# A layer of attention and ternary FFN on one core: work moved between engines and along their instruction orders

**Profiler page.** One profiled execution on the slowest core, in us unless ns is written; L12 is line 12 of the kernel. 1 busy time (PEld: TensorE's weight loads), 2 busy tenths in 40 slices (PEclk: granted clock), 3 DMA queues, 4 the chain that ended last, 5 costly groups with the idle time before them and its releaser, 6 DMA issues.

```text
span 123.4 us, 3959 instructions
## 1 busy us (share of the span) xinstructions
PE 109.7 (89%) x1467; PEld 76.6 (62%) x1467; DVE 112.6 (91%) x429; ACT 93.0 (75%) x214; POOL 86.5 (70%) x145
## 2 busy tenths in 40 slices
PE   4998999999999999969998989999498969699770
PEld 1255548949678495755874858594467657474760
DVE  2899999899799997999989999899999998999992
ACT  4675584979979799796699878959477959599600
POOL 2276979489697896884997579798989187903340
PEclk9999999999999999999999999999999999999999
DMA  4894000000000000000000000000202022020204
GB/s 123 278 341 173 3 0 5 0 0 3 5 3 0 0 5 0 0 3 0 5 0 0 0 5 0 0 5 3 88 5 85 5 85 84 6 85 8 90 14 156
DMA packets 3186, 5.16 MB, mean 42 GB/s; under 512 B 480, under 2 KB 1120, under 8 KB 3168
## 3 DMA queue, kind: packets, MB, share of 16 engines
q1 hardware_dynamic: 2880, 4.79, 11.1%
q10 hardware_dynamic: 288, 0.13, 0.4%
HBM read 2.82 MB, written 2.10 MB: 40 GB/s over the span
## 4 chain that ended last, share of the span: by engine, by line
DVE 35%; ACT 16%; POOL 15%; PE 15%; issue 13%; DMA 3%; SPq 1%; DVEq 0%; POOLq 0%
ACT prob L376 11%; DVE psQ L731 8%; POOL xn L502 6%; DVE h_both L782 5%; POOL root L490 4%; POOL rms L523 3%; DVE v_lo L758 3%; DMA x<-in_x 3%; DVE x L809 3%; DVE bn L676 3%; ACT xT_hi L361 2%; DVE xT_lo L707 2%; DVE xn L701 2%; ACT p_hi L382 2%; PE psT L1014 2%
## 5 line engine op out<-in xcount | busy, mean ns | idle before, releaser
L502 POOL TENSOR_SCALAR xn<-x,nmean,rstd 128x128 f32<-128x128 f32 x56 | 25.3, 465 | 7.8 <-DVE rstd L775 7.2
L376 ACT ACTIVATE prob<-psS,nbias,scl 128x512 f32<-128x512 f32 x32 | 24.7, 778 | 1.3 <-DVE nbias L736 1.2
L508 POOL TENSOR_TENSOR p_lo<-prob,p_hi 128x512 f16<-128x512 f32 x18 | 20.8, 1157 | 6.9 <-ACT p_hi L382 6.8
L731 DVE TENSOR_REDUCE psQ<-psS 128x1 f32<-128x512 f32 x32 | 21.0, 687 | 0.3 <-PE psS L1071 0.3
L782 DVE SCALAR_TENSOR_TENSOR h_both<-h_both,psS 128x512 f16<-128x512 f16 x32 | 20.5, 679 | 0.1
L395 ACT ACTIVATE psS<-psS 128x512 f32<-128x512 f32 x32 | 17.8, 591 | 0.6 <-PE psS L1123 0.4
L402 ACT ACTIVATE h_both<-psS 128x512 f16<-128x512 f32 x32 | 17.6, 619 | 0.0
L1014 PE MATMUL psT<-ident,xn 128*128 128x128 f32 x60 | 9.4, 279 | 5.9 <-POOL xn L502 4.7
L490 POOL TENSOR_TENSOR root<-mv,p_half 128x8 f32<-128x8 f32 x8 | 13.2, 1646 | 0.7
L1086 PE MATMUL psO<-v_hi,p_hi 128*128 128x128 f16 x72 | 13.3, 219 | 0.0
L1087 PE MATMUL psO<-v_lo,p_hi 128*128 128x128 f16 x72 | 13.3, 219 | 0.0
(11 more groups left out here) (173 smaller groups left out, 319.8 us busy)
## 6 DMA issues: line engine op xcount, KB each, us to landing
x<-in_x SPq DMA_DIRECT2D x7, 256.0 KB, 5.3
out<-x SPq DMA_DIRECT2D x7, 256.0 KB, 2.0
ffn_w<-in_w_up_t SPq DMA_DIRECT2D x1, 256.0 KB, 4.1
ffn_w<-in_w_down_t SPq DMA_DIRECT2D x1, 256.0 KB, 4.3
out<-x SPq DMA_DIRECT2D x2, 128.0 KB, 1.7
w_nat<-in_w SPq DMA_DIRECT2D x1, 192.0 KB, 2.7
x<-in_x ACTq DMA_DIRECT2D x1, 128.0 KB, 2.7
x<-in_x SPq DMA_DIRECT2D x1, 128.0 KB, 2.5
```

The source lines that it names most:

```text
L376: nc.scalar.activation(prob[:, s % 2, j, :], psS[j][:, :], ACT.Exp, bias=nbias[:, j:j + 1], scale=scl[:, EXP_SCALE:EXP_SCALE + 1], accum_o ...
L502: last = nc.gpsimd.tensor_scalar(xn[:, n % 2, t * D:(t + 1) * D], x[:, n % GROUPS, t * D:(t + 1) * D], nmean[:, u, t:t + 1], rstd[:, u, t: ...
L508: nc.gpsimd.tensor_tensor(p_lo[:, s % 2, j, :], prob[:, s % 2, j, :], p_hi[:, s % 2, j, :], ALU.subtract).then_inc(plo_pool, 1)
L731: nc.vector.tensor_reduce(nmax[:, j:j + 1], psS[j][:, :], AX.X, ALU.max, negate=True).then_inc(max_done, 1)
```

**Timings so far.**

- measured time: 125.58 us
- span of the profiled execution: 123.4 us
- TensorE matmuls busy: 109.7 us (89%)
- VectorE busy: 112.6 us (91%)
- ScalarE busy: 93.0 us (75%)
- GpSimd busy: 86.5 us (70%)
- chain that ended last: VectorE 35%, ScalarE 16%, GpSimd 15%, TensorE 15%, issue 13%

**Reference program.**

```python
def layer(x, W, b, w_up, w_down):          # x (8, 512, 128)
    x = x + attention(layernorm(x), W, b)
    return x + ffn(layernorm(x), w_up, w_down)

def attention(x, W, b):
    q, k, v = split(einsum('bsd,fd->bsf', x, W) + b, 3)
    a = einsum('bik,bjk->bij', q, k) / 128
    a = softmax(a, axis=1)                 # over the queries i
    return einsum('bij,bjk->bik', a, v)

def ffn(x, w_up, w_down):
    return ternary_linear(gelu(ternary_linear(x, w_up)), w_down)

def ternary_linear(x, w):
    alpha = mean(abs(w))
    w_t = sign(w) * (abs(w) > 0.5 * alpha)
    rms = sqrt(sum(x * x, -1)) / sqrt(x.shape[-1])
    return einsum('bsd,fd->bsf', x / (rms + 1e-8), w_t)
```

**Patch.** Of the four tiles of norm 7, two stay on VectorE and two go to GpSimd. In the list of VectorE, the sums of the roots and their reciprocals stand earlier: for the norm of group 1 of the FFN at the head of the last attention step, and for later ones at the end of the step before. In the last attention step VectorE also takes the low part of the values between the first and the second maximum. The sums of the absolute FFN weights are taken later on ScalarE, added up by TensorE behind the transposes of norm 2 and in another bank, and their thresholds are taken in the second attention step; GpSimd's two comparisons with them go to the second and the eighth step. The first key matmuls wait for each operand by itself, the scores of group 0 are called tile by tile, and the statistics of groups 1 and 2 are taken in two calls of two tiles.

```diff
--- before.py
+++ after.py
@@ -253,7 +253,7 @@
                 return range(0, 2)
             if n == 1:
                 return range(0, 2)
-            return range(0, TILES) if n == A_END - 1 else range(0)
+            return range(0, 2) if n == A_END - 1 else range(0)
 
         def splits(s):
 
@@ -403,7 +403,6 @@
 
             row_sums()
             augment_weights()
-            weight_sums()
             key_query_head()
             first_x_head(0)
             first_x_head(1)
@@ -411,6 +410,7 @@
             first_kq_head(0)
             first_kq_head(1)
             x_head(1)
+            weight_sums()
             kq_head(1)
             exp(0, 0)
             exp(0, 1)
@@ -425,12 +425,15 @@
                     p_head(s, 0)
                     exp(s, 2)
                     exp(s, 3)
-                    p_head(s, 1)
                     if s < A_END - 2:
+                        p_head(s, 1)
                         x_head(s + 2)
-                    v_head(s)
-                    p_head(s, 2)
-                    if s == A_END - 2:
+                        v_head(s)
+                        p_head(s, 2)
+                    else:
+                        p_head(s, 1)
+                        v_head(s)
+                        p_head(s, 2)
                         x_head(s + 2)
                     continue
                 if s + 1 < A_END:
@@ -509,6 +512,7 @@
                                         ALU.subtract).then_inc(plo_pool, 1)
 
             def compare_below(m):
+                pool.wait_ge(thresholds_ready, 1)
                 nc.gpsimd.tensor_scalar(t_lt[:, m, :], ffn_w[:, m, :], scl[:, NT_UP + m:NT_UP + m + 1], None,
                                         ALU.is_lt).then_inc(below_ready, 1)
 
@@ -532,10 +536,6 @@
             apply_norm(1)
             roots(2)
             apply_norm(2)
-            pool.wait_ge(thresholds_ready, 1)
-            compare_below(0)
-            pool.wait_ge(thresholds_ready, 1)
-            compare_below(1)
             for s in range(A_END):
                 if s >= 1:
                     if s >= 2:
@@ -547,6 +547,10 @@
                         p_rest(s - 1, 2)
                     if pool_tiles(s + 2):
                         apply_norm(s + 2)
+                    if s == 1:
+                        compare_below(0)
+                    if s == A_END - 1:
+                        compare_below(1)
                     if s + 3 >= A_END:
                         roots(s + 3)
             apply_norm(A_END + 2)
@@ -569,10 +573,10 @@
 
         @block.vector
         def _(dve):
-            def first_stats(tiles):
-                dve.wait_ge(x_loaded[0] if 0 in tiles else x0_rest_loaded, 16)
+            def first_stats(n, tiles):
+                dve.wait_ge(x0_rest_loaded if n == 0 and 0 not in tiles else x_loaded[n], 16)
                 for t in tiles:
-                    last = nc.vector.bn_stats(bn[:, 0, t, :], x[:, 0, t * D:(t + 1) * D])
+                    last = nc.vector.bn_stats(bn[:, n, t, :], x[:, n, t * D:(t + 1) * D])
                 if TILES - 1 in tiles:
                     last.then_inc(bn_done, 1)
 
@@ -710,8 +714,8 @@
 
             def thresholds():
                 dve.wait_ge(wsum_total, 1)
-                nc.vector.tensor_scalar(scl[:, T_UP:T_DN + 1], psQ[:, 0:2], 0.5 / (F * D), None, ALU.mult)
-                nc.vector.tensor_scalar(scl[:, NT_UP:NT_DN + 1], psQ[:, 0:2], -0.5 / (F * D), None,
+                nc.vector.tensor_scalar(scl[:, T_UP:T_DN + 1], psO[:, 0, 0:2], 0.5 / (F * D), None, ALU.mult)
+                nc.vector.tensor_scalar(scl[:, NT_UP:NT_DN + 1], psO[:, 0, 0:2], -0.5 / (F * D), None,
                                         ALU.mult).then_inc(thresholds_ready, 1)
 
             def ternary(m):
@@ -847,15 +851,16 @@
             nc.vector.memset(part[:, :], 0.0)
             nc.vector.memset(ones[:, :], 1.0)
             nc.vector.memset(big[:, :], 1.0).then_inc(consts, 1)
-            first_stats((0, 1))
-            first_stats((2, 3))
+            first_stats(0, (0, 1))
+            first_stats(0, (2, 3))
             bias_shares()
             combine_stats(0)
             weight_maxima()
             shifted_variance(0)
             weight_shifts()
             with_biases()
-            token_stats(1)
+            first_stats(1, (0, 1))
+            first_stats(1, (2, 3))
             column_maxima()
             maxima_diagonal()
             apply_norm(0)
@@ -866,7 +871,8 @@
             exp_scale()
             out_scale()
             key_scale()
-            token_stats(2)
+            first_stats(2, (0, 1))
+            first_stats(2, (2, 3))
             value_scale()
             first_x_rest(0)
             key_query_rest()
@@ -876,7 +882,6 @@
             first_kq_rest(0)
             first_kq_rest(1)
             value_weight_rest()
-            thresholds()
             x_rest(1)
             maximum(0, 0)
             maximum(0, 1)
@@ -890,6 +895,7 @@
             combine_stats(3)
             divide_values(0)
             maximum(1, 0)
+            thresholds()
             maximum(1, 1)
             exp_bias(1, 0)
             maximum(1, 2)
@@ -925,17 +931,17 @@
                     if s <= 3:
                         combine_stats(s + 3)
                     continue
+                reciprocal_sums(s - 1)
                 add_attention(s - 2)
-                reciprocal_sums(s - 1)
+                norm_reciprocal(s + 2)
                 maximum(s, 0)
+                v_rest(s - 1)
                 maximum(s, 1)
                 exp_bias(s, 0)
-                v_rest(s - 1)
                 maximum(s, 2)
                 maximum(s, 3)
                 exp_bias(s, 1)
                 x_rest(s + 1)
-                norm_reciprocal(s + 2)
                 ternary(0)
                 combine_stats(s + 3)
                 token_stats(s + 4)
@@ -962,13 +968,14 @@
             h_rest(A_END + 1, 2)
             combine_stats(A_END + 5)
             h_rest(A_END + 1, 3)
+            norm_reciprocal(A_END + 4)
             add_attention(A_END - 1)
             rms_reciprocal(A_END)
             add_ffn(A_END)
             for s in range(A_END + 2, B_END - 1):
                 x_rest(s + 1)
-                if s + 2 < B_END:
-                    norm_reciprocal(s + 2)
+                if s == B_END - 3:
+                    norm_reciprocal(B_END - 1)
                 h_rest(s, 0)
                 if s == A_END + 4:
                     combine_stats(A_END + 7)
@@ -980,6 +987,8 @@
                 h_rest(s, 3)
                 if s == A_END + 3:
                     token_stats(A_END + 7)
+                if s + 3 < B_END - 1:
+                    norm_reciprocal(s + 3)
                 rms_reciprocal(s - 1)
                 add_ffn(s - 1)
             h_rest(B_END - 1, 0)
@@ -1026,9 +1035,12 @@
                 last.then_inc((t_half, t_done)[h], 1)
 
             def first_keys(h):
+                pe.wait_ge(mhi_ready, 1)
+                pe.wait_ge((xhi_half, xhi_ready)[h], 1)
+                nc.tensor.matmul(first_k[h], m_hi[:, :], xT_hi[:, 0, halves[h]], start=True, stop=False)
                 pe.wait_ge((xlo_half, xlo_ready)[h], 1)
-                nc.tensor.matmul(first_k[h], m_hi[:, :], xT_hi[:, 0, halves[h]], start=True, stop=False)
                 nc.tensor.matmul(first_k[h], m_hi[:, :], xT_lo[:, 0, halves[h]], start=False, stop=False)
+                pe.wait_ge(m_split, 1)
                 nc.tensor.matmul(first_k[h], m_lo[:, :], xT_hi[:, 0, halves[h]], start=False,
                                  stop=True).then_inc((k_half, k_done)[h], 1)
 
@@ -1192,23 +1204,28 @@
             first_transposes(0)
             first_transposes(1)
             keep_warm(4)
-            pe.wait_ge(m_split, 1)
             first_keys(0)
             first_keys(1)
-            pe.wait_ge(wsum_ready, 1)
-            nc.tensor.matmul(psQ[:, 0:2], ones[:, :], wsum[:, :], start=True, stop=True).then_inc(wsum_total, 1)
             transposes(1)
-            scores(0, (0, 1))
+            scores(0, (0,))
+            scores(0, (1,))
             project_keys(1)
-            scores(0, (2, 3))
+            scores(0, (2,))
+            scores(0, (3,))
             project_values(0)
             transposes(2)
+
+            pe.wait_ge(kqlo_ready, 2)
+            pe.wait_ge(wsum_ready, 1)
+            nc.tensor.matmul(psO[:, 0, 0:2], ones[:, :], wsum[:, :], start=True, stop=True).then_inc(wsum_total, 1)
             for s in range(1, A_END):
                 scores(s)
                 if s + 1 < A_END:
                     project_keys(s + 1)
                 project_values(s)
                 if s == 1:
+
+                    pe.wait_ge(thresholds_ready, 1)
                     weigh_whole(0, range(TILES))
                 else:
                     weigh_values(s - 1)
```

**Estimate beforehand.** VectorE, 91% busy over the span, was taken to set the pace, so VectorE time removed or gaps closed count. 0.9 + 0.3 + 0.3 - 0.1 = 1.4 us gave 124.2 us, range 123.3 to 125.1 us.

**Effect.** Faster: a run takes 1.3% less time than it did.

The changed kernel takes 124.02 us (123.6 to 124.33), the kernel before 125.62 us on the same chip; the ratio is 0.9874 with a 95% interval of 0.9834 to 0.9914. The span of the profiled execution fell from 123.4 to 121.9 us.

What follows compares the result with a forecast made beforehand.

Steps and rivals of the forecast that it cites:

- norm 7 shared with GpSimd: Group 7's normalization: two of four operations go to GpSimd, sparing VectorE 1.0 us; transposes start 0.8 to 0.9 us earlier; 0.9 us gained.
- The last attention step: Norm 9's sum at the head starts normalization about 2 us earlier, a comparison follows, ScalarE loses up to 0.4 us; net 0.3 us.
- The sums of the roots in the FFN: FFN steps: earlier sums end GpSimd's 2.84 us wait and close VectorE gaps of 0.48 and 0.32 us; 0.3 us gained.
- The head: First steps: almost nothing moves; thresholds cost VectorE about 0.2 us in the second step, against some 0.1 us from earlier key matmuls.
- The strongest way to the other side: Last-step exponentials held back by v_lo's 0.86 us, plus threshold and comparison in filled steps, cost 1.5 us together, giving 125.7 us.

**Why the prediction was right, and which of its steps were not.**

The forecast was 124.2 us in a range of 123.3 to 125.1 us, and 124.02 us was measured. The direction, the size and the main place were right. Each of the three gains was off in size, one of them by its whole amount, and the reason given for the largest was incomplete. The terms of the forecast, 0.9, 0.3 and 0.3 us less 0.1 us, were 1.20, -0.11 and 0.54 us less 0.14 us in the traces. So it is partly luck that 1.4 us and 1.49 us agree so well.

Lengths from the traces are taken here between the starts of one VectorE instruction that comes once in each step, the low part of the transposed tokens.

**Main cause: norm 7 shared with GpSimd, forecast 0.9 us, worth 1.2 us in the traces, of which 0.92 us is a stall of VectorE that went away.** The prediction took half of the 2.02 us for four tiles on VectorE, and counted 1.0 us of work spared. That step failed: a tile takes 0.34 us, and one of the four took 1.25 us because it stood still while GpSimd ran a subtraction (54.04 to 55.19 us; the slow tile 54.02 to 55.28 us). What the share took away was above all that overlap. With the share as the only change, the kernel took 124.53 us against 125.46 us. With no work moved, and the subtraction only held back until VectorE had done its four tiles, it took 124.4 us against 125.25 us, and the stretch from group 6 to group 7 was 0.92 us shorter, of the 1.21 us that the share gives. With the share, and the two spared tiles taken a second time on VectorE into an unused buffer, that stretch was 0.92 us shorter too. So 0.92 us is the stall and 0.29 us the work. The two tiles fill 0.51 us of VectorE's list, but some 0.2 us of it came back as a wait: GpSimd, with two tiles more, ends its next roots at 55.16 us, and VectorE's sum of them starts at 55.19 us, 0.99 us after the statistics ahead of it, against 0.78 us where all four tiles stay on VectorE without the stall.

The prediction also had the transposes start 0.8 to 0.9 us earlier, with ScalarE behind them, and TensorE's wait of 1.15 us for the last tile did end. This was not what counted: the transposes started 5.93 us into the stretch with the two tiles taken twice and 6.32 us into it with the subtraction held back, and it took 7.95 us in both. The Trainium skill, page "SBUF — State Buffer", section "Who interferes with whom", has the rule: VectorE's tensor_scalar can use a second pair of SBUF ports, which it shares with GpSimd, and whichever of the two instructions comes second is blocked until the first is done. The trace agrees for the subtraction, 1.25 us in place of 0.34 us and an end 0.09 us after GpSimd's, but it can't confirm which came second, as VectorE's record starts first by 0.02 us. For every GpSimd instruction it does not hold here: the tiles at 53.52 and 53.77 us ran while GpSimd took roots of 128x8 elements (52.44 to 54.15 us) and still took 0.34 us each, and the measurement decides.

**The last attention step, forecast 0.3 us, brought nothing: the stretch from attention group 7 to the FFN's group 2 became 0.11 us longer.** The prediction took the sum for GpSimd's norm 9 at the head of the step and let a comparison follow that norm. The step that failed was to net GpSimd's lead (2 us earlier, 1.57 us spent on the comparison) into time. In the kernel before VectorE waited only 0.17 us for GpSimd's next roots, so a lead of GpSimd had almost no gap to close. Against it VectorE waited 0.64 us for the last exponential, where it had waited 0.26 us for TensorE, and its ternary weights took 1.10 us beside GpSimd's comparison in place of 0.72 us. But the new order was not idle: with it undone and the comparison left in the step, the kernel took 125.48 us, against 125.25 us for the kernel before on the same chip, as VectorE then waited 1.75 us for the roots. It pays for the comparison that the change put there. No kernel had the new order and the comparison where it was, so whether that would be faster still is open.

**The sums of the roots in the FFN, forecast 0.3 us, brought 0.54 us in the traces.** With this part undone the changed kernel took 124.58 us, 0.993 of the kernel before on its chip, where the whole change takes 0.9874. The mechanism was right, and the size was too small: the gap of 0.32 us at norm 15 went, which made that step 0.27 us shorter, and the rest of the 0.54 us came in pieces of 0.1 us or less from the other steps. GpSimd's own wait of 2.84 us was not the measure: it turned into 1.14 us for the sum and 1.42 us for the mean squares.

**The head, forecast a loss of 0.1 us, lost 0.14 us in the traces.** The two small operations that make the thresholds of the ternary weights stand in the second attention step, which became 0.13 us longer (8.32 against 8.19 us from group 2 to group 3). The 0.1 us from earlier key matmuls did not come: the first of them started at 9.48 instead of 9.91 us, and the low part of group 1 at 12.13 instead of 12.09 us. VectorE took its half of norm 1 no earlier (10.14 against 10.10 us), and then waited for ScalarE's copy of the transposes. Timeline of the kernel after, VectorE:

```profile
12.13 0.69 DVE L711 SCALAR_TENSOR_TENSOR xT_lo<-psT,xT_hi 128x512 f16<-128x512 f32 x1 [0.21 <-ACT xT_hi L361]
```

This was read from the traces alone; no run undid it.

**The strongest way to the other side** was that late exponentials, thresholds and the comparison eat the gain, with 125.7 us. ScalarE did wait 0.82 us for the first bias of the last step, and its table load, which follows the last exponential, began 0.57 us earlier than before (69.36 against 69.93 us) though VectorE had entered the step 1.02 us earlier: so 0.45 us were lost, near the 0.4 us that the prediction allowed. They cost little, for behind the table load ScalarE had waited 0.70 us for the transposes of norm 9, and with the early sum it no longer waits there. The comparison was the real danger, and the early sum had disarmed it.

**What to carry to other kernels.**

Look at the least and the most of a group before dividing its time by its count: 2.02 us for four tiles was three of 0.34 us, and one of 1.25 us that stood still for 0.9 us beside another engine. Where one instruction is far longer than its like, see what GpSimd ran between its start and its end; moving either of the two, or one wait on the engine that has time, can give more than taking work away: 0.92 us against 0.29 us here. And when a change moves two things into one step, undo them singly: an order that seems to bring nothing may be paying for the other part.

**What the runs showed of the hardware that was not expected.**

A float32 tensor_scalar of VectorE, SBUF to SBUF, 128x128, took 0.34 us beside an idle GpSimd and also beside GpSimd's roots of 128x8 elements. It took 1.25 us when it began 0.02 us ahead of GpSimd's subtraction of 128x512 elements in the record, and ended 0.09 us after it. The slow tile came back in the same place when the changed kernel took all four tiles of norm 7 on VectorE again (1251 ns, and 1254 ns in the kernel before).

VectorE's ternary operation, which has two SBUF inputs, was held for a shorter time. Timelines of the changed kernel with all four tiles of norm 7 on VectorE:

```profile
68.82 1.57 POOL L516 TENSOR_SCALAR t_lt<-ffn_w,scl 128x512 f16<-128x512 f32 x1
```
```profile
69.14 0.90 DVE L723 SCALAR_TENSOR_TENSOR tern<-ffn_w,scl,t_lt 128x512 f16<-128x512 f32 x1
```

Where it was not held it took 0.72 us. It began 0.32 us into GpSimd's comparison and lost 0.18 us here; in the changed kernel it began 0.13 us into it and lost 0.38 us. In both it ended as if it had been free to run 0.50 us after the comparison began, and well before that was over (70.04 against 70.39 us). The Trainium skill, page "SBUF — State Buffer", section "Summary: rules for kernel authors", says that when a VectorE operation has two SBUF inputs and the GpSimd one reads SBUF, the second to issue is blocked until the first finishes. That they contend, the trace agrees; in the length it differs, and the measurement decides: about 0.50 of 1.57 us. GpSimd can lose too: in the changed kernel its four tiles of norm 10 (from 73.30 us) took 2.27 us beside the other ternary operation (73.31 us, 0.72 us), and four tiles take 1.75 us elsewhere.
